# Two attention stages: fillers in other slots, x normalised on ScalarE, a ring of three banks in the second

## The diff under test

The lists of fillers are rearranged. The projection comes one slot later (in even slots instead of odd ones), and in the first stage pairs of q stand in odd slots. The normalising of x moves from VectorE to ScalarE as an activation with scale and bias; for it GpSimd computes the offset -mean*rstd in two more small operations a sequence. In the second stage the product with the values fills one PSUM bank instead of two, and the fillers rotate through three banks. VectorE waits for the normalised tiles ahead of new statistics, which in the second stage come two slots later.

```diff
@@ class Norm
+            def offsets(self, pool, b):
+                self.wait_rstd(pool, b)
+                pool.tensor_tensor(self.offset, self.mv[:, :, 0], self.rstd, ALU.mult).then_inc(offset_steps, 1)
+                pool.wait_ge(offset_steps, 2 * (b + self.seqs0) + 1)
+                pool.tensor_tensor(self.offset, zero4[:], self.offset, ALU.subtract).then_inc(offset_steps, 1)
...
+            def normalise(self, eng, b, t):
+                if self.on_act:
+                    eng.wait_ge(offset_steps, 2 * (b + self.seqs0) + 2)
+                    eng.activation(self.xn[:, t % self.tiles, :], x_sb[:, b * NT + t, :], ACT.Identity,
+                                   bias=self.offset[:, t:t + 1], scale=self.rstd[:, t:t + 1]).then_inc(self.xn_done, 1)
+                    return
...
@@ def attention
             if L == 0:
-                x_at = {0: (0, 1), 1: (2, 3)}
-                before_t = {0: ["x0"], 1: ["x2", "wo"], 2: ["q0"], 3: ["wo"], 4: ["q3"], 5: ["wo"], 6: ["q5"], 7: ["wo"]}
-                after_t = {0: ["o", "x1"], 1: ["o", "x3"], 2: ["o", "v0"], 3: ["o", "q2"], 4: ["o"], 5: ["o", "v1"],
-                           6: ["o"], 7: ["o", "q7"]}
-                after_pv = {0: ["k0"], 1: ["k1"], 2: ["q1"], 4: ["q4"], 6: ["q6"]}
+                before_t = {0: ["wo"], 1: ["x2"], 2: ["wo"], 3: ["q1"], 4: ["wo"], 5: ["q3"], 6: ["wo"], 7: ["q6"]}
+                after_t = {0: ["o", "x0"], 1: ["o", "x3"], 2: ["o"], 3: ["o", "q2"], 4: ["o"], 5: ["o", "q4"],
+                           6: ["o", "q5"], 7: ["o", "q7"]}
+                after_pv = {0: ["x1"], 1: ["q0"], 2: ["v0"], 4: ["k0"], 6: ["k1"], 7: ["v1"]}
             else:
-                before_t = {0: ["x0"], 1: ["wo"], 2: ["q0"], 3: ["wo"], 4: ["q2"], 5: ["wo"], 6: ["q3"], 7: ["wo"]}
-                after_t = {0: ["o", "x1"], 1: ["x3"], 2: ["o"], 3: ["q1"], 4: ["o"], 6: ["o"]}
-                after_pv = {0: ["x2"], 1: ["k0"], 2: ["v0"]}
+                before_t = {0: ["wo"], 1: ["x2"], 2: ["wo"], 3: ["q0"], 4: ["wo"], 5: ["q1"], 6: ["wo"], 7: ["q3"]}
+                after_t = {0: ["o", "x0"], 2: ["o"], 4: ["o"], 5: ["q2"], 6: ["o"]}
+                after_pv = {0: ["x1"], 1: ["x3"], 2: ["v0"], 3: ["k0"]}
+            STATS = 3 if L == 0 else 5
...
-                        elif name == "wo" and at >= 5 and (at - 5) // 2 < NSEQ * NT:
-                            made.append(("wo", (at - 5) // 2 // NT, (at - 5) // 2 % NT))
+                        elif name == "wo" and at >= 6 and (at - 6) // 2 < NSEQ * NT:
+                            made.append(("wo", (at - 6) // 2 // NT, (at - 6) // 2 % NT))
...
+            RING = 2 if L == 0 else 3
...
             def bank(p):
-                return 6 + item[p] % 2
+                return 8 - RING + item[p] % RING
...
                 def room(p):
-                    at_least(pe, f_free, item[p] - 1)
+                    at_least(pe, f_free, item[p] - RING + 1)
...
-                            last = pe.matmul(psum[:, 4 + h // 4, (h % 4) * OW:(h % 4 + 1) * OW],
+                            to = psum[:, 4 + h // 4, (h % 4) * OW:(h % 4 + 1) * OW] if L == 0 else \
+                                psum[:, 4, h * OW:(h + 1) * OW]
+                            last = pe.matmul(to,
...
@@ scalar: after the hi part of x; vector loses the same
+                    if kind == "x" and i < NT - 2:
+                        norm.normalise(act, b, i + 2)
...
+                        if n == 7 and it + 2 < NSEQ:
+                            norm.normalise(act, it + 2, 0)
+                            norm.normalise(act, it + 2, 1)
...
@@ vector
-                        if n == 3 and it + 2 < NSEQ:
+                        if n == STATS and it + 2 < NSEQ:
...
+                            norm.wait_tiles(dve, it + 1)
                             norm.statistics(dve, it + 2)
-                        if n in (6, 7) and it + 2 < NSEQ:
-                            norm.normalise(dve, it + 2, n - 6)
```

More of the change, by code:

```diff
@@ L177, in gpsimd @@
                 pool.memset(neghalf[:], -0.5)
+                pool.memset(zero4[:], 0.0)
                 pool.memset(epsilon[:], EPS)
@@ L337, in program, with __init__ @@
         norm_sems = [counter(f"norm_{n}") for n in ("stats", "meanvar", "rstd_step", "rstd", "xn")]
-        norm_counts = {"sequences": 0, "steps": 0, "rstds": 0}
+        norm_counts = {"sequences": 0, "steps": 0, "rstds": 0, "offsets": 0}
         class Norm:
-            def __init__(self, space, double, tiles=NT):
+            def __init__(self, space, double, tiles=NT, on_act=False):
                 self.double = double
+                self.on_act = on_act
                 self.seqs = norm_counts["sequences"]
+                self.seqs0 = norm_counts["offsets"]
+                norm_counts["offsets"] += NSEQ if on_act else 0
                 self.steps0, self.rstds0 = norm_counts["steps"], norm_counts["rstds"]
@@ L355, in __init__ @@
                 self.rstd, self.t1, self.t2 = (space.cut([NT], F32) for _ in range(3))
+                self.offset = space.cut([NT], F32)
                 self.holder = space.cut([1], F32)
@@ L387, in rstds @@
                     pool.tensor_tensor(self.rstd, self.t1, neghalf[:], ALU.pow).then_inc(self.rstd_done, 1)
+                    if self.on_act:
+                        self.offsets(pool, b)
                     return
@@ L395, in rstds, with wait_tiles @@
                 pool.tensor_tensor(self.rstd, self.t1, self.t2, ALU.mult).then_inc(self.rstd_done, 1)
+                if self.on_act:
+                    self.offsets(pool, b)
             def wait_rstd(self, eng, b):
                 eng.wait_ge(self.rstd_done, START + self.rstds0 + self.per_rstds * (b + 1))
-            def normalise(self, dve, b, t):
-                self.wait_rstd(dve, b)
-                dve.tensor_scalar(self.xn[:, t % self.tiles, :], x_sb[:, b * NT + t, :], self.mv[:, t, 0:1],
+            def offsets(self, pool, b):
[4 more added lines that the diff above has]
+            def normalise(self, eng, b, t):
+                if self.on_act:
+                    eng.wait_ge(offset_steps, 2 * (b + self.seqs0) + 2)
+                    eng.activation(self.xn[:, t % self.tiles, :], x_sb[:, b * NT + t, :], ACT.Identity,
+                                   bias=self.offset[:, t:t + 1], scale=self.rstd[:, t:t + 1]).then_inc(self.xn_done, 1)
+                    return
+                self.wait_rstd(eng, b)
+                eng.tensor_scalar(self.xn[:, t % self.tiles, :], x_sb[:, b * NT + t, :], self.mv[:, t, 0:1],
                                   self.rstd[:, t:t + 1], ALU.subtract, ALU.mult).then_inc(self.xn_done, 1)
+            def wait_tiles(self, eng, b):
+                eng.wait_ge(self.xn_done, START + (b + self.seqs + 1) * NT)
+                eng.wait_ge(self.mv_done, START + (b + self.seqs + 1) * NT)
             def wait_normalised(self, eng, b, t):
                 eng.wait_ge(self.xn_done, START + (b + self.seqs) * NT + t + 1)
+        offset_steps = sem("norm_offsets")
+        zero4 = ctx.enter_context(nc.sbuf_tensor("zero4", [P, NT], F32))
         ATT = ("s_full", "s_free", "max", "less", "exp", "t_full", "t_hi", "t_free", "pv_full", "reciprocal", "pv_free",
@@ L428, in attention @@
             s = work()
-            norm = Norm(s, double=(L == 0), tiles=2)
+            norm = Norm(s, double=(L == 0), tiles=2, on_act=True)
             kbd = s.cut([2, 2, OC, HPG, NKEY], F16)
@@ L667, in turned_hi @@
                                    psum[0:NKEY, 2:4, :].rearrange("p a n -> p (a n)"), ACT.Copy).then_inc(t_hi, 1)
+                norm.normalise(act, 0, 0)
+                norm.normalise(act, 0, 1)
                 for it in turns:
@@ L709, in divide @@
                     g0 = U0 + b * NU + u
-                    ov = psum[:, 4:6, 0:4 * OW].rearrange("p a (h x) -> p a h x", x=OW)
+                    if L == 0:
+                        ov = psum[:, 4:6, 0:4 * OW].rearrange("p a (h x) -> p a h x", x=OW)
+                    else:
+                        ov = psum[:, 4, 0:8 * OW].rearrange("p (a h x) -> p a h x", a=2, x=OW)
                     rv = rinv[:, g0 % 2].rearrange("p (a h) -> p a h", a=2)
@@ L747, in item_lo @@
                     last.then_inc(f_free, 1)
-                    if kind == "x" and i < NT - 2:
-                        norm.normalise(dve, b, i + 2)
                 def add_to_x(p, b, t):
@@ L762, in vector @@
                 norm.statistics(dve, 0)
-                norm.normalise(dve, 0, 0)
-                norm.normalise(dve, 0, 1)
                 for it in turns:
```

## The program it belongs to

```
xn  = (x - mean(x)) / sqrt(var(x) + eps)            # layer norm
q, k, v = xn @ Wq, ctx @ Wk, ctx @ Wv               # 16 heads
out = softmax(mask(q @ k.T * scale)) @ v
x   = x + out @ Wo (+ bo)
x   = x + ffn(layernorm(x))                         # two other blocks, not touched
```

## Baseline

| | |
|---|---|
| median of 3 runs | 2501.05 us (2500.92 to 2505.52) |
| profiled execution, its own time | 2503.45 us |
| its span in the profile | 2501.7 us |
| TensorE busy over the span | 1988.6 us (79%) |
| VectorE / ScalarE / GpSimd busy | 1680.6 / 1008.4 / 583.8 us |
| 50 to 650 us (nearly all first attention): TensorE, VectorE, ScalarE busy, granted clock | 517.38, 385.44, 202.01 us, 0.99 |
| 1250 to 1650 us (preparation and most of the second attention): the same | 323.43, 251.79, 140.37 us, 0.91 |

### Its profile

The page is one execution under the profiler, slowest core; times in us unless marked ns, Lnnn a source line. Parts: engine busy times, 40 slices in busy tenths (PEclk is TensorE's granted clock), DMA queues, the critical chain, the costliest instruction groups (busy, mean ns, idle before and its releaser), DMA issues. The chain is left out here.

```text
span 2501.7 us, 35649 instructions
## 1 busy us (share of the span) xinstructions
PE 1988.6 (79%) x13832; PEld 1119.9 (45%) x13832; DVE 1680.6 (67%) x2624; ACT 1008.4 (40%) x1514; POOL 583.8 (23%) x520
## 2 busy tenths in 40 slices
PE   2699989989975799999999478888873567777786
PEld 2365655556643344444444255555552223333332
DVE  6566666666556644444443677777766799999997
ACT  2233333333324433323333233433435756666672
POOL 0122122221110011110100011111110355556562
PEclk9999999999996799999999789999997889999997
DMA  7000000000101100000000300000000000000000
GB/s 272 1 1 1 1 1 1 1 1 1 68 1 70 43 0 0 0 0 0 0 0 1 119 1 1 1 1 1 1 1 34 1 1 17 17 17 17 17 17 34
DMA packets 22261, 47.76 MB, mean 19 GB/s; under 512 B 4465, under 2 KB 4593, under 8 KB 20721
## 3 DMA queue, kind: packets, MB, share of 16 engines
q1 hardware_dynamic: 22144, 46.10, 5.0%
HBM read 37.71 MB, written 8.39 MB: 18 GB/s over the span
## 5 line engine op out<-in xcount | busy, mean ns | idle before, releaser
L604 PE MATMUL psum<-w_mem,work_mem 128*128 128x512 f16 x1152 | 285.1, 406 | 64.9 <-DVE work_mem L745 61.0
L792 POOL TENSOR_TENSOR work_mem<-work_mem 128x616 f32<-128x616 f32 x128 | 155.8, 1217 | 759.5 <-DVE work_mem L698 759.5
L666 ACT ACTIVATE work_mem<-psum 77x1024 f16<-77x1024 f32 x128 | 130.6, 1020 | 380.7 <-PE psum L572 380.7
L522 PE MATMUL psum<-work_mem,w_mem 128*128 128x512 f16 x1152 | 263.1, 379 | 9.9 <-DVE work_mem L730 8.2
L1481 PE MATMUL psum<-work_mem,w_mem 128*128 128x512 f16 x1024 | 252.2, 398 | 7.0 <-DVE work_mem L1647 5.7
L1126 PE MATMUL psum<-w_mem,work_mem 128*128 128x512 f16 x1024 | 232.0, 389 | 17.1 <-DVE work_mem L1187 17.1
L1112 PE MATMUL psum<-work_mem,w_mem 128*128 128x512 f16 x1024 | 241.9, 379 | 0.0
L1469 PE MATMUL psum<-w_mem 128*128 128x512 f16 x512 | 139.7, 399 | 110.0 <-DVE w_mem L1617 97.8
L703 DVE TENSOR_TENSOR work_mem<-psum,work_mem 77x1024 f16<-77x1024 f32 x128 | 155.8, 1217 | 86.7 <-ACT work_mem L666 86.2
L604 PEld LDWEIGHTS psum<-w_mem,work_mem 128*128 128x128 f16 x1152 | 115.5, 103 | 215.7 <-DVE work_mem L745 70.1
L1711 POOL TENSOR_TENSOR work_mem<-work_mem 128x512 f32<-128x512 f32 x120 | 165.1, 1401 | 120.0 <-DVE work_mem L1610 120.0
(11 more groups left out here) (231 smaller groups left out, 3620.9 us busy)
## 6 DMA issues: line engine op xcount, KB each, us to landing
x_sb<-in_x SPq DMA_DIRECT2D x8, 1024.0 KB, 14.3
out_x<-x_sb SPq DMA_DIRECT2D x8, 1024.0 KB, 4.3
w_mem<-in_w_fc SPq DMA_DIRECT2D x1, 4096.0 KB, 14.7
work_mem<-in_w_proj SPq DMA_DIRECT2D x1, 4096.0 KB, 12.7
work_mem<-in_w2T SPq DMA_DIRECT2D x4, 1024.0 KB, 10.4
work_mem<-in_L_wkv SPq DMA_DIRECT2D x1, 3072.0 KB, 14.0
w_mem<-in_w1T SPq DMA_DIRECT2D x3, 1024.0 KB, 6.9
work_mem<-in_L_wq SPq DMA_DIRECT2D x1, 2048.0 KB, 7.6
```

Of the source, the lines that this page charges most:

```text
L522: last = pe.matmul(psum[:, bank(p), :], wq[:, wi, k, j * P:(j + 1) * P], xT[:, xi, k, :], start=(n == 0), stop=(n == 3 * KC - 1))
L604: last = pe.matmul(psum[:, bank(p), :], oT[:, t % 2, oi, c, :], wo[:, wi, c, :], start=(n == 0), stop=(n == 3 * OC - 1))
L666: act.activation(eT[0:NKEY, g0 % 2, 0].rearrange("p h n -> p (h n)"), psum[0:NKEY, 2:4, :].rearrange("p a n -> p (a n)"), ACT.Copy).then_i ...
L792: pool.tensor_tensor(e[:, g0 % 2], e[:, g0 % 2], mx[:, g0 % 2].unsqueeze(2).to_broadcast([P, 8, NKEY]), ALU.subtract).then_inc(less, 1)
```

## On the chip

Run time went down by 2.6%.

The changed kernel took 2439.45 us (median of 4 runs, 2436.18 to 2441.17) against 2503.28 us for the kernel before beside it: a ratio of 0.9741, 95% interval 0.9727 to 0.9755. Its profiled execution took 2441.17 us, with a span of 2439.1 us.

The account below looks back on a forecast made before the run. TensorE was taken to set the pace in both attentions, stopped by waits for evacuations VectorE had yet to finish. 2501 us less 18 (first attention), 40 (second) and 12 (clock) gave 2431 us, range 2388 to 2472.

Parts of the forecast that it names:

- the projection's wait in the second attention: Second attention: 24.7 us of waits behind the output's evacuation should nearly vanish with a slot between output and projection.
- the second attention, 40 us of waits forecast: Second attention: waits of about 60 us beyond the stage's start fall to 20, saving 40 us.
- The clock's share: Second attention: granted clock of 0.91 may rise with fewer pauses; 12 us allowed.
- the first attention, 18 us forecast: First attention: waits of about 68 us fall to 50, saving 18 us.
- The waits of the projection for the output: First attention: 16.7 us behind the output's evacuation should nearly vanish with a slot put between.
- the scores: First attention: their 7.4 us wait behind the queries is hidden by v1.
- the second query of a pair: First attention: wanted after about 1.3 us, evacuation ends after 1.7; adds 0.4 us, 24 times.
- the ring of three: Second attention: three filler banks should take most of the 15.6 us of waits at the turning of x.
- Normalising on ScalarE: Both attentions: VectorE loses 64 normalisations of 0.54 us, worth little while it isn't the limit.
- The feared pile-up of normalising on ScalarE: Slower case: normalising queues behind exponentials; with crowded x, 9 us more per sequence, ending near 2517 us; slower 0.07.
- The crowding of x: Other half of the slower case: all of x in two slots; 144 us lost against 128 saved; slower 0.07.

## Review

### Why the prediction was right, and where it missed

The time was forecast at 2431 us (2388 to 2472), and the changed kernel took 2439.45. The direction and the main mechanism held; the division between the two stages did not. That the total came so close is in part luck: the first attention gave 17 us less than forecast, the second 14 us more (66.0 against 40 of waits and 12 of clock).

- **Main cause, as forecast: the projection's wait in the second attention.** It used an output whose two parts ScalarE and VectorE were still to write: in the case looked at VectorE waited 0.87 us for ScalarE's part, and TensorE 3.11 us for VectorE's. A slot later that wait fell from 41.8 to 1.4 us over the stage. With the old order of fillers (the short products between the main ones) put back in this stage alone the kernel took 2493.9 us and the stage 480.1; with that old order and only the projection moved two slots later, 2446.1 us and 432.4. So 47.7 of the 66.0 us that the stage gained come from that distance, measured with the ring of three banks in place.
- **Missed in size: the second attention, 40 us of waits forecast, 51.6 measured.** The prediction read the waits in a window that ended at 1770 us, while the stage runs to 1908; the projection's row was 24.7 us there and 41.8 over the whole stage. The clock's share, forecast at 12 us, was by estimate 16: the time at 1.2 GHz went from 75.2 to 42.7 us.
- **Missed step: the first attention, 18 us forecast, 0.9 measured.** The waits of the projection for the output and of the scores went as forecast (19.2 to 1.4 us, 7.4 to none). But the prediction put 50 us of waits as left, and 66.9 were. It had named the right places (the turned tiles of x: x1 behind the output, x3 behind x2; and the first query, q0, behind x3), and the second query of a pair cost 7.7 us against the 9.6 it gave. It overlooked the queries that stand behind an output's bank just after VectorE's statistics (14.9 us). Above all it gave the clock no term there. The waits in the crowded x slots come one upon another, and TensorE's clock falls once in nearly every sequence, so that q0 ran 4.2 to 5.3 us instead of 2.75. In all 47.8 us at 1.2 GHz instead of 30.7 took, by estimate, 8.6 us back, more than the 7.0 that the waits had given. With v0 (values) and q0 exchanged and nothing else, that stage took 666.0 us instead of 680.8 and the kernel 2425.3. With that stage's old order and the projection two slots later it took 662.9, with 10.2 us at 1.2 GHz. That it is the closeness of the waits that brings the clock down is read from the timeline; no run tried it apart from the waits themselves.
- **Missed in size: the ring of three, hardly a part.** The prediction gave it most of 15.6 us. With two banks in the second attention the kernel took 2444.3 us and the stage 428.2 instead of 426.5. The third bank did remove the wait that was meant: a turned tile of x waits 9.3 us in all for the output's bank with two, 9.0 in the kernel before, and not at all with three. But other waits took its place (x behind other x 6.1 us instead of 1.4, the product with the values 6.0 instead of 2.5), so that all waits fell only from 36.2 to 33.1 us.
- **Normalising on ScalarE: worth little, as forecast.** With it back on VectorE in both stages the kernel took 2444.8 us, and the stages 683.8 and 425.5.
- **The feared pile-up of normalising on ScalarE,** 9 us a sequence, did not come true: beyond the preparation ahead of each stage the turning of x waited 1.3 us in all for ScalarE's normalising in the second attention and not at all in the first. The crowding of x, the other half of that fear, did cost the first attention most of its gain: 14.8 us came back with v0 and q0 exchanged alone.

Two rules of the Trainium skill bear on this. Its page "TensorE: Matmul & The Clock Gate", section "A second HAM failure mode: psum-queue depth-cycling", says that small idle gaps of TensorE between groups of products, with PSUM banks cycled through, can make the clock swing between its two levels. The trace of the changed kernel agrees: the query that took 5.30 us stands behind waits of 1.41, 1.00 and 1.96 us, none of them long. The page "Perfetto Trace Analysis", of the Trainium skill, section "Optimization Strategy", says that a gap which repeats evenly can mean that there are too few buffers. Here the repeating gap at the projection was not that: with three banks and the old order the projection still waited 54.5 us, and two slots more of distance took that away and 47.7 us off the stage.

What stays open: how the 12.4 us that the stage gained beside the old lists divide between the ring, the normalising, the single bank for the product with the values and the later statistics; the last two were put back in no run. And with two banks the whole kernel took 4.9 us more, its stage only 1.7: runs of the changed kernel alone spread over 5.0 us (2436.2 to 2441.2), and its second attention took 424.5 us instead of 426.5 in the trace of a run that left it unchanged, so the difference is not told from this spread.

### What to carry to other kernels

When one engine waits for data that another has just been asked to evacuate, first move the consumer a slot away; more buffers did not help this wait for data, which with three banks and the old order came to 54.5 us. When short fillers that need each other (here the turned x and the first query) are put side by side, count the waits between them and add a term for the clock: waits of 1 to 2 us that look small can cost as much again in half-speed products behind them (here 7.6 us of waits and an estimated 8.6 us of clock). And read the waits over the whole stage, from its first to its last instruction, before they are summed.

### What the runs showed of the hardware

- In the first attention the length followed two numbers of the trace: the sum of TensorE's waits, and half of the time at 1.2 GHz. From the changed kernel to the one with v0 and q0 exchanged these say 7.6 + 8.6 = 16.2 us less, measured 14.8; to the one with the old order and a late projection 2.4 + 18.8 = 21.2, measured 17.9; from the kernel before to the changed one 7.0 less and 8.6 more, so 1.6 longer, measured 0.9 shorter. Half of the time at 1.2 GHz is an estimate, as TensorE also waits in that time.
- The sum of the waits did not tell how long the clock was low. After 165 us of the first attention the kernel with the old order and a late projection has 54.2 us of waits and no time at 1.2 GHz; the one with v0 and q0 exchanged has 46.2 us of waits and 20.5 us at 1.2 GHz.
- The normalisation of a 128x512 tile took 0.80 us as an activation with scale and bias on ScalarE (timeline of the changed kernel), 0.54 us as a two-step operation with scalars on VectorE in the kernel before.
